# Joint steps of a fused four-layer kernel: sums on TensorE placed between two expert units, and value products and scans of the first twenty steps cut into halves

**Profiler page.** The page is one execution under the profiler, slowest core; times in us unless marked ns, Lnnn a source line. Parts: engine busy times, 40 slices in busy tenths (PEclk is TensorE's granted clock), DMA queues, the critical chain, the costliest instruction groups (busy, mean ns, idle before and its releaser), DMA issues. The chain is left out here.

```text
span 1497.5 us, 18717 instructions
## 1 busy us (share of the span) xinstructions
PE 1171.4 (78%) x5568; PEld 540.4 (36%) x5568; DVE 1141.2 (76%) x3062; ACT 734.8 (49%) x1603; POOL 681.7 (46%) x823
## 2 busy tenths in 40 slices
PE   3514997899998877766677778898989889989885
PEld 1202454555545443323221323333333333333222
DVE  5888645757988897888978786787888778778217
ACT  4645684255443344232310457656566456645772
POOL 7433673465777678467550122124421532153312
PEclk9855997999999998887866788999999999999998
DMA  3000104321111100012221301002020302000001
GB/s 110 0 1 0 48 1 109 81 74 64 43 43 43 28 29 0 0 24 46 47 43 39 67 1 37 27 14 39 1 37 4 49 1 37 4 1 1 4 1 56
DMA packets 33682, 47.02 MB, mean 31 GB/s; under 512 B 5023, under 2 KB 18207, under 8 KB 33279
## 3 DMA queue, kind: packets, MB, share of 16 engines
q1 hardware_dynamic: 30990, 43.84, 13.1%
q10 hardware_dynamic: 2592, 2.00, 0.5%
HBM read 39.14 MB, written 6.68 MB: 31 GB/s over the span
## 5 line engine op out<-in xcount | busy, mean ns | idle before, releaser
L1691 ACT ACTIVATE RB<-PS 128x512 f32<-128x512 f32 (+3 forms) x768 | 327.8, 496 | 220.5 <-PE PS L673 216.9
L621 PE MATMUL PS<-B 96*128 96x512 bf16 (+3 forms) x768 | 256.4, 356 | 67.6 <-DVE B L1258 24.1
L1964 POOL TENSOR_SCALAR_AFFINE_SELECT RB<-RB 128x512 f32<-128x512 f32 x128 | 81.3, 635 | 411.5 <-ACT RB L1691 411.5
L1189 DVE CUSTOM_DVE_ANT_0 PS<-PS,w_msk 128x128 f32<-128x128 f32 (+3 forms) x512 | 243.6, 503 | 29.3 <-PE PS L621 28.9
L673 PE MATMUL PS<-B 96*128 96x512 bf16 (+3 forms) x768 | 242.7, 338 | 23.1 <-ACT RB L1691 21.4
L1192 DVE TENSOR_REDUCE SS<-PS 128x1 f32<-128x512 f32 x256 | 175.3, 685 | 44.3 <-PE PS L621 43.2
L690 PE MATMUL PS<-RB,B 128*32 128x512 f32 (+3 forms) x1536 | 171.4, 519 | 14.0 <-ACT RB L1698 14.0
L621 PEld LDWEIGHTS PS<-B 96*128 96x128 bf16 x768 | 77.5, 102 | 218.5 <-DVE SS L1189 67.3
L1870 POOL TENSOR_TENSOR RB<-RB,B 128x512 f32<-128x512 f32 x64 | 82.4, 1290 | 89.0 <-DVE RB L1017 66.8
L673 PEld LDWEIGHTS PS<-B 96*128 96x128 bf16 x768 | 75.6, 100 | 103.5 <-ACT RB L1691 63.9
L1536 ACT ACTIVATE RB<-PS 128x512 f32<-128x512 f32 x72 | 42.8, 596 | 128.4 <-PE PS L438 128.3
(11 more groups left out here) (261 smaller groups left out, 2239.2 us busy)
## 6 DMA issues: line engine op xcount, KB each, us to landing
B<-scrW SPq DMA_DIRECT2D x128, 128.0 KB, 3.0
B<-scrQ SPq DMA_DIRECT2D x72, 128.0 KB
scrQ<-B SPq DMA_DIRECT2D x6, 384.0 KB, 3.0
B<-scrK SPq DMA_DIRECT2D x36, 64.0 KB
X<-in_x SPq DMA_DIRECT2D x8, 256.0 KB, 8.7
out_dram<-X SPq DMA_DIRECT2D x7, 256.0 KB, 3.2
B<-in_w SPq DMA_DIRECT2D x3, 576.0 KB, 5.4
B<-in_zeros SPq DMA_DIRECT2D x9, 128.0 KB
```

The lines of the kernel that those rows point to most:

```text
L621: pe.matmul(p[:, 0:w], qs[u % 3][:, h, 128 * i:128 * i + 128], keys_of(u, h)[:, 512 * c:512 * c + w], start=True, stop=True).then_inc(s["m ...
L1189: ins = dve.tensor_tensor_reduce(p, p, msk[:, 512 - w:512], 1.0, LOWEST, ALU.add, ALU.max, MX[:, u % 2, i, h, c:c + 1])
L1691: act.activation(RB[:, 4 * (step % 3) + z, 0:w], bank(bank_of["score", step, z])[:, 0:w], ACT.Exp).then_inc(s["ex2"], 1)
L1964: pool.affine_select(out=pb, in_=pb, compare_op=ALU.is_ge, fill=0.0, base=0, pattern=[[0, 4], [1, 128]], channel_multiplier=-1).then_inc(s ...
```

**Starting point.**

| | before |
|---|---|
| median of three runs | 1509.01 us |
| lowest and highest | 1503.67, 1511.28 us |
| profiled execution, own time | 1498.92 us |
| its span | 1497.5 us |
| PE busy | 1171.4 us (78%) |
| DVE (VectorE) busy | 1141.2 us (76%) |
| ACT (ScalarE) busy | 734.8 us (49%) |
| POOL (GpSimd) busy | 681.7 us (46%) |
| mean granted TensorE clock | 0.892 of full speed |

**Computes.**

```python
# 16 heads of 8 channels, C = 2 decays; q, k: rotated, elu + 1
def step(carry, inp):
    M, Z = carry
    q_t, k_t, v_t, b_t = inp
    M = M * b_t[:, :, None, None] + (k_t[:, :, None] * v_t[:, None, :])[:, None]
    Z = Z * b_t[:, :, None] + k_t[:, None, :]
    num = jnp.einsum('bd,bcde->be', q_t, M)
    den = jnp.einsum('bd,bcd->b', q_t, Z) + EPS
    return ((M, Z), num / den[:, None])
# beside it, of the layer before:
g = silu(einsum('th,efh->tef', x, w1_e)); u = einsum('th,efh->tef', x, w3_e)
routed = einsum('tef,ehf,te->th', g * u, w2_e, combine)
```

**Modification.** Below step 20 the product of value and key and each of the two scans are issued as two instructions of 512 tokens. VectorE's order in such a step is now: product of half 0, scan of half 0 with the first decay, product of half 1, scan of half 0 with the second decay, scan of half 1 with the first decay, then head slice and `gated_m` of the first unit, then scan of half 1 with the second decay. The second half starts from column 511 of the first. TensorE signals each half of the projection, and takes bank 0 back once the half 0 scans are done (`m_c` = 2n + 1), bank 1 after those of half 1. In all joint steps with expert units TensorE runs `query_c` after the first unit, where it ran ahead of both. The counts of `vr_c`, `kvv_c` and `m_c` follow. From step 20 on VectorE's instructions are those of before.

```diff
...
@@ -525,15 +525,14 @@
                 b, j = divmod(n, 9)
                 i = VALUE[n]
                 if j:
-                    room(i)
-                    room(i + 1)
                     if j == 1:
                         pe.wait_ge(s["xf_d"], 2 * b + 2)
                     for h in range(2):
-                        ins = pe.matmul(bank(i + h), wvr[:, j - 1, :], cf(XF, 2 * b + h), start=True, stop=True)
-                    ins.then_inc(s["vr_c"], 1)
+                        room(i + h)
+                        pe.matmul(bank(i + h), wvr[:, j - 1, :], cf(XF, 2 * b + h), start=True,
+                                  stop=True).then_inc(s["vr_c"], 1)
                 for h in range(2):
-                    banks.lend(i + h, s["m_c"], n + 1)
+                    banks.lend(i + h, s["m_c"], 2 * n + (h + 1 if n < ROWS_FROM else 2))
 
             def query_c(n):
                 b, j = divmod(n, 9)
@@ -633,11 +632,13 @@
                     ready_1(0)
                 for n in first_unit(step):
                     first_1(FIRST_BANKS[n % 4], 0, n)
-                if 0 <= step - 2 < 36:
+                if not beside(step) and 0 <= step - 2 < 36:
                     query_c(step - 2)
-                for v in beside(step):
+                for q, v in enumerate(beside(step)):
                     between_m(v)
                     experts(v)
+                    if q == 0 and 0 <= step - 2 < 36:
+                        query_c(step - 2)
                 if step < 35:
                     value_c(step + 1)
                 if step % 9 in (4, 5) and step < 36:
@@ -1094,36 +1095,48 @@
                 experts(v)
 
 
-            def value_c(n):
+            def value_c(n, h=None):
+
                 b, j = divmod(n, 9)
+                first, last = (0, 1) if h is None else (h, h)
                 if j:
-                    v = bank(VALUE[n], 2)
+                    v = bank(VALUE[n] + first, last - first + 1)
                     if j == 1:
                         dve.wait_ge(s["ft_d"], 4 * b + 4)
-                    dve.wait_ge(s["vr_c"], 8 * b + j)
-                    dve.tensor_tensor(v, batch(B[KD], b), v, ALU.mult).then_inc(s["kvv_c"], 1)
-
-            def memory_c(n, c):
+                    dve.wait_ge(s["vr_c"], 16 * b + 2 * j + last - 1)
+                    k = batch(B[KD], b)[:, 512 * first:512 * last + 512]
+                    dve.tensor_tensor(v, k, v, ALU.mult).then_inc(s["kvv_c"], last - first + 1)
+
+            def memory_c(n, c, h=None):
+
                 b, j = divmod(n, 9)
-                src = bank(VALUE[n], 2)
+                first, last = (0, 1) if h is None else (h, h)
+                part = slice(512 * first, 512 * last + 512)
                 if c == 0:
                     if j:
-                        dve.wait_ge(s["kvv_c"], 8 * b + j)
+                        dve.wait_ge(s["kvv_c"], 16 * b + 2 * j + last - 1)
                     else:
                         dve.wait_ge(s["kc_c"], b + 1)
                         dve.wait_ge(s["gate_d"], 4 * b + 4)
-                    if n == 0:
-                        dve.wait_ge(s["so_m"], 48)
-                    if n == ROWS_FROM:
-                        dve.wait_ge(s["b_m"], 64)
-                    if n == BESIDE:
-                        dve.wait_ge(s["tp0"], 24)
-                        dve.wait_ge(s["xb_d"], 8)
-                    if last_with(n, 0) is not None:
-                        dve.wait_ge(s["sum_c"], last_with(n, 0) + 1)
-                ins = dve.tensor_tensor_scan(MEM[n][c], batch(BETA[c], b), src, 0.0, ALU.mult, ALU.add)
+                    if first == 0:
+                        if n == 0:
+                            dve.wait_ge(s["so_m"], 48)
+                        if n == ROWS_FROM:
+                            dve.wait_ge(s["b_m"], 64)
+                        if n == BESIDE:
+                            dve.wait_ge(s["tp0"], 24)
+                            dve.wait_ge(s["xb_d"], 8)
+                        if last_with(n, 0) is not None:
+                            dve.wait_ge(s["sum_c"], last_with(n, 0) + 1)
+                if first == 1:
+                    dve.wait_ge(s["m0_c"] if c == 0 else s["m_c"], n + 1 if c == 0 else 2 * n + 1)
+                ins = dve.tensor_tensor_scan(MEM[n][c][:, part], batch(BETA[c], b)[:, part],
+                                             bank(VALUE[n] + first, last - first + 1),
+                                             MEM[n][c][:, 511:512] if first == 1 else 0.0, ALU.mult, ALU.add)
                 if c:
-                    ins.then_inc(s["m_c"], 1)
+                    ins.then_inc(s["m_c"], last - first + 1)
+                elif h == 0:
+                    ins.then_inc(s["m0_c"], 1)
 
             def weight_c(b):
 
@@ -1196,15 +1209,27 @@
                 units = [v for v in beside(step) if v < 9 * NG]
                 for n in first_unit(step):
                     highest(0, n)
-                if step < 36:
+                if step >= ROWS_FROM and step < 36:
                     value_c(step)
                     memory_c(step, 0)
+                if step < ROWS_FROM:
+                    value_c(step, 0)
+                if step < ROWS_FROM:
+                    memory_c(step, 0, 0)
+                if step < ROWS_FROM:
+                    value_c(step, 1)
+                if step < ROWS_FROM:
+                    memory_c(step, 1, 0)
+                if step < ROWS_FROM:
+                    memory_c(step, 0, 1)
                 for v in beside(step)[0:1]:
                     between_m(v)
                 for v in units[0:1]:
                     gated_m(v)
-                if step < 36:
+                if step >= ROWS_FROM and step < 36:
                     memory_c(step, 1)
+                if step < ROWS_FROM:
+                    memory_c(step, 1, 1)
                 for v in beside(step)[1:2]:
                     between_m(v)
                 for v in units[1:2]:
@@ -1605,7 +1630,7 @@
                         act.wait_ge(s["si_m"], 36)
                         act.wait_ge(s["oc_m"], 3)
                     else:
-                        act.wait_ge(s["m_c"], n)
+                        act.wait_ge(s["m_c"], 2 * n)
                     act.wait_ge(s["ft_d"], 4 * b + 4)
                     act.activation(bank(VALUE[n], 2), batch(B[KD], b), ACT.Copy).then_inc(s["kc_c"], 1)
 
@@ -1886,7 +1911,7 @@
             def memory_c(n):
                 b = n // 9
                 z = MSUM[n]
-                pool.wait_ge(s["m_c"], n + 1)
+                pool.wait_ge(s["m_c"], 2 * n + 2)
                 if n % 9 == 0:
                     pool.wait_ge(s["ft_d"], 4 * b + 4)
                 if n == ROWS_FROM:
@@ -2055,7 +2080,7 @@
             cuts_home(1)
             fill_k(0)
             load_k(0)
-            sp.wait_ge(s["vr_c"], 32)
+            sp.wait_ge(s["vr_c"], 64)
             sp.dma_start(WW[:, 0:8, :], I["wE"]).then_inc(s["w_we"], 16)
             sp.wait_ge(s["q_c"], 36)
             fill_q(1)
```

More of the change, by code:

```diff
@@ L50 @@
 xb_d xf_d pj_d t_d rot_d er_d ft_d beta_d gate_d
-vr_c kc_c kvv_c m_c sum_c q_c nm_c eps_c wr_c wx_c wt_c wc_c
+vr_c kc_c kvv_c m0_c m_c sum_c q_c nm_c eps_c wr_c wx_c wt_c wc_c
 dv_f po_f xo_f z_f af_f nx_f x_f
```

**Outcome.** New time over old: 0.9952, so close to no change.

The changed kernel takes 1496.11 us against 1503.49 us for the kernel before (medians of 19 runs each, more runs of both than the table above has). The ratio is 0.9952, with a 95% interval of 0.9933 to 0.9970: a gain of 7.4 us, or 0.5%. The two traced executions happen to lie further apart, 1498.92 and 1488.73 us, so what the traces say of single stretches adds up to 10.2 us and not to 7.4.

A forecast was written before the change was run, and what follows sets the result against it. In the first twenty joint steps VectorE and TensorE were taken to bound each other in a loop, with neither full. The terms 10 + 4 - 4 gave 10 us net, hence 1499 us, range 1488 to 1511.

The forecast's parts named there:

- the halves' 6 us: First twenty steps: about 10 us off VectorE's projection wait, against perhaps 4 us for shorter instructions.
- The wait for the projection: First twenty steps: freeing bank 0 half a scan pair earlier removes about 10 of VectorE's 12.5 us wait.
- The cost of the cut: VectorE, first twenty steps: 0.13 us more per pair, 57 pairs, 7 us at most, perhaps 4.
- The waits ahead of the gated product: First twenty steps: query sums behind the first unit take 4 us off VectorE's 15.1 us wait.
- The way to slower that was named: TensorE already the limit, waits move to second unit's gated product, 7 us VectorE time stays: about 1517 us; slower 0.14.
- The later steps: Stages after the first twenty joint steps keep their order and pass the 10 us net gain on.

The follow-up runs named there:

- the halves alone: Changed kernel with query sums put back ahead of both units; half instructions and early return of bank 0 kept: 1496.89 us against 1500.23 before, ratio 0.998.
- the cut alone: Against the halves-alone kernel: both halves where the whole instruction stood, both banks returned after the last scan; 1505.2 us against 1500.23 before, ratio 1.0041.

**Why the prediction was right in its time, and which of its terms were off.**

The prediction was 1499 us, 10 us under the 1509.01 known then; measured are 7.4 us (1503.49 to 1496.11, ratio 0.9952, 0.9933 to 0.9970). That 1499 lies only 2.9 us from 1496.11 is partly luck: the three runs it started from were 5.5 us above the median of nineteen, and its gain was 2.6 us too large. The gain itself, 0.48%, sits at the edge of the 0.5% that the chances were split at, and its interval reaches to both sides of it. The forecast rested on three terms: 10 us from VectorE's wait for the value projection, 4 us from its waits ahead of the experts' gated product, and 4 us against them for the shorter instructions. All of it was to come from the first twenty steps, and the later ones were to keep their order and only pass it on.

**The main cause is the new place of the query sums on TensorE, not the halves.** With that edit alone the kernel is 10.7 us faster (ratio 0.9931, 0.9909 to 0.9952); with the halves alone 3.3 us (0.998, 0.9959 to 1.0002). Both together gave 7.3 us on the same chip. So the change gains what the sums gain, less some 3 us that the halves cost on top of it. The prediction had given the halves a net of 6 us and the sums 4. Counted the other way round the shares look different: put on top of the halves, the sums add 4.0 us (standard error 1.4), just the prediction's term. What no order of counting gives is the halves' 6 us: put in first they gain 3.3 us, and put in on top of the sums they lose 3.4 (standard error 1.5).

**The wait for the projection: seen rightly, credited wrongly.** VectorE idled 12.5 us in the first twenty steps until the projection was there, because TensorE had to wait for the whole second scan before it might write the two PSUM banks of the item. With halves this wait is 0.4 us in the changed kernel and 1.0 us with the halves alone; more than the 10 us forecast went. The early return of the first bank, with the order of the half scans, is worth time: the kernel that has it but not the new place of the sums is 8.3 us faster than one with the same cut and both banks returned late (1496.89 against 1505.2). With the sums between the units the same step is worth 5 to 6 us. Most of that pays for the cut.

**The cost of the cut: too low. This is the term that failed.** 4 us were taken, 7 named as the most. VectorE's busy time in the stretch rose by 7.6 us (203.4 to 211.0). With the instructions cut but the banks returned and the scans placed as before, it rose by 7.9 us, and the kernel took 0.41% (0.19 to 0.64) longer, 6 us; with the sums between the units the same cut cost 0.59%, some 9 us. What failed is that the scans' rate would hide the fixed cost. A pair of half scans lasts 2.47 or 2.48 us by the means where one of 1024 columns lasts 2.28, so 0.19 to 0.20 more and not 0.13 or less; the first halves take 1.21 to 1.22 us and the second ones, which start from a column of the first, 1.25 to 1.27. The Trainium skill, "VectorE: DVE Perf Modes", in its section on the TRN2 errata, states a fixed extra latency per instruction with a source in SBUF and advises tiles of 512 elements or more. The direction agrees with this trace; 57 instructions more, all at 512, still cost 7.9 us of busy time.

**A wait that the prediction did not have.** All scans of the first decay below step 20 write one place, so each has to wait until GpSimd has added the last pair. In the kernel before the whole scans came late enough, and that wait did not show. In the changed kernel the scans start earlier and idle 5.6 us for GpSimd (4.6 us with the halves alone). With the same cut and the banks returned late it is 0 us, and 0.4 with the sums between the units as well. So part of the handover's 12 us was met again at the next buffer.

**The waits ahead of the gated product: seen rightly, too small, and not the sums' alone.** 4 us were expected and 9.7 us went (14.6 to 4.9). The sums' place alone took 7.5 us (14.6 to 7.1), but the halves alone took 6.5 as well (14.6 to 8.1), with the sums where they were. The prediction had booked the halves' gain at the projection only. The two parts draw in large part on the same wait, 9.7 us together and not 14.0, which fits that their gains do not add up. It is the early handover that did it and not the cut: with the same cut and the banks returned late, 14.5 us stay. The expert units share one PSUM bank for gate and one for up, and the order before had TensorE run the projection and the sums, about 1.9 us each, ahead of the first unit's products. The chain in one step of the kernel before, from TensorE's timeline: the projection waits for the scan, the sums follow, and only then come the products of the experts.

```profile
410.49 1.96 PE L533 MATMUL PS<-B,WW 128*128 128x512 f32 x4 [1.11 <-DVE B L1124]
412.28 0.60 PE L335 MATMUL PS<-w_ident,WX 128*128 128x128 f32 x4
412.71 1.88 PE L552 MATMUL PS<-SS,w_hspread 128*128 128x512 f32 x4
414.43 0.60 PE L335 MATMUL PS<-w_ident,RB 128*128 128x128 f32 x4
414.87 1.06 PE L453 MATMUL PS<-B,RB 128*128 128x128 f32 x8
```

In the changed kernel the sums (L551) follow the first unit's gate and up products (L438, L441), and a head slice's projection (L484) and the second unit's products follow them:

```profile
426.23 1.02 PE L438 MATMUL PS<-B 128*128 128x512 f32 x2
...
427.09 1.02 PE L441 MATMUL PS<-B 128*128 128x512 f32 x2
...
427.95 1.88 PE L551 MATMUL PS<-B,w_hspread 128*128 128x512 f32 x4
...
429.67 1.02 PE L484 MATMUL PS<-B,WW 128*128 128x512 f32 x2
430.52 1.05 PE L453 MATMUL PS<-B,RB 128*128 128x128 f32 x8
```

Why between the units, and not merely later: with the sums behind both units and all else as before, the kernel took 0.22% longer (0 to 0.44). The waits ahead of the gated product fell there too, to 8.5 us, but VectorE's wait for the projection doubled to 24.5 us. Both places put the sums ahead of the next projection. Between the units they run where TensorE would otherwise wait for VectorE to free the up bank (3.7 us of such waits at the matmul, against 7.3 with the sums behind both units), and TensorE idles 31.4 us in the first twenty steps against 40.6. Behind both units TensorE waits first and runs the sums then, while VectorE waits for the projection. That reading fits all these waits; no run separates its parts further.

**The way to slower that was named** (TensorE already the limit, 7 us of VectorE time lost; 1509 + 7 is 1516 us, not 1517) did not come about: TensorE's waits for the up bank did rise in the changed kernel, from 2.4 to 8.0 us at the matmul, but the waits of VectorE, busy 92% of the stretch, fell by more than its added work.

**The later steps: put at nothing.** The sixteen later steps are 2.8 us shorter in the trace although VectorE's instructions there are the same. They do not all keep their order: as far as step 26 work of the experts runs beside them, and TensorE's sums move there too. The forecast's 10 us were to come from the first twenty steps, which gave 5.7 us in this trace and 6.4 in a second one of the same kernel; the total came nearer to it with the help of a stretch that it had left out.

**What stays open.** Why the later steps are shorter is not known. It is not the sums alone: these steps took 163.4 to 163.8 us in the kernels with the sums' place alone, the cut alone and both together, 164.4 with the cut and the sums between the units, 165.1 with the halves alone, 165.7 with the sums behind both units and 166.6 before, one trace each (two of the kernel with both), and the cut alone has the sums where they were. It may be how the two parts meet at step 20; that wasn't isolated. That the changed kernel is slower than the sums alone rests on 3.5 us with a standard error of 1.5. What the cut costs and what the early return gives once the sums stand between the units comes from ratios taken on two chips.

VectorE's time in the first twenty steps adds up. Before, it idled 12.5 us (projection) + 14.6 (gated product) + 0 (GpSimd) of 31.3 us; changed, 0.4 + 4.9 + 5.6 of 18.0. The three waits are 16.2 us shorter and all others together 2.9 us longer, which leaves 13.3 us less idle time. VectorE is busy 7.6 us more, and 13.3 - 7.6 = 5.7 us is the measured shortening of the stretch.

**What to carry to other kernels.**

When two engines hand each other work in a loop, first ask what else stands in the order of the instructions between the handover and the next thing that the other engine needs: moving 1.9 us of independent work per step into the slot where TensorE would have waited anyway gave 10.7 us and added no instruction, while one slot later it gave nothing. Cutting the handover's instruction into halves removed 12 us of wait and kept at most 3. Before cutting, price every added instruction on the engine that sets the pace, and look for the next buffer that its earlier start will run into. Time the parts of a combined change apart, and do not add their gains where both shorten the same wait: here one part alone beat, or at least equalled, the whole.

**What the runs showed of the hardware that had not been expected.**

The same VectorE instruction takes up to 3.7 times as long while GpSimd works. The sum on SBUF operands at line 1046 of the kernel before (128x512) lasts between 665 and 2484 ns, median 681. Three of the sixteen last over 2 us, and all three start under GpSimd's addition of a pair, as in this stretch of that kernel's timeline:

```profile
432.16 2.36 POOL L1896 TENSOR_TENSOR B<-B 128x1024 f32<-128x1024 f32 x1 [0.92 <-DVE B L1124]
432.58 2.48 DVE L1046 SCALAR_TENSOR_TENSOR B<-RB 128x512 f32<-128x512 f32 x1
```

GpSimd's instruction ends at 434.52 us and VectorE's at 435.06, 0.54 us later, where alone it lasts 0.67. The Trainium skill, "SBUF — State Buffer", in the section "Who interferes with whom", says that VectorE and GpSimd share a pair of ports under an exclusive lock; this row agrees. The scans, which read one operand from PSUM, stayed at 2250 to 2289 ns all through, under GpSimd's additions too. Hence busy time is not work: with the sums behind both units VectorE did the same instructions in the stretch in 192.0 us instead of 203.4, mostly since fewer of those with operands in SBUF alone met GpSimd (the sum at line 1040 there takes 936 ns on average, against 1527 ns for the same sum before), and the kernel was none the faster. In the changed kernel the same effect makes a part of the 7.6 us of added busy time: the sum at line 1047 (1046 before) rose from 1124 to 1323 ns on average, eight times, 1.6 us.
